# Dense attention output stage on eight NeuronCores: centred projection weights, norms without a mean, serial block loads

**Trace summary.** The page is one execution under the profiler, slowest core; times in us unless marked ns, Lnnn a source line. Parts: engine busy times, 40 slices in busy tenths (PEclk is TensorE's granted clock), DMA queues, the critical chain, the costliest instruction groups (busy, mean ns, idle before and its releaser), DMA issues. The chain is left out here.

```text
span 2715.4 us, 29865 instructions; the slowest of 8 cores (2698.8 to 2715.4 us)
## 1 busy us (share of the span) xinstructions
PE 2186.6 (81%) x9921; PEld 861.0 (32%) x10120; DVE 1003.7 (37%) x1367; ACT 1122.0 (41%) x1260; POOL 164.3 (6%) x167
## 2 busy tenths in 40 slices
PE   4899999999856337887899899987886999999820
PEld 1322222222222113332344344433332444444300
DVE  2223332323214656654423222146555223221155
ACT  3577879888922214554222022025564121111120
POOL 2000000000002430000000000000000000000000
PEclk9999999999978759998999999998998999999965
DMA  8000000000051150000244644320000443444315
GB/s 116 8 9 9 1 9 9 9 1 1 1 155 62 45 110 1 1 1 16 48 77 70 105 70 78 68 68 1 1 1 16 78 74 65 74 72 75 54 48 199
DMA packets 46785, 129.43 MB, mean 48 GB/s; under 512 B 11168, under 2 KB 15520, under 8 KB 44720
## 3 DMA queue, kind: packets, MB, share of 16 engines
q0 software_dynamic: 28656, 89.47, 20.1%
q1 hardware_dynamic: 17984, 38.04, 4.0%
HBM read 200.11 MB, written 16.78 MB: 80 GB/s over the span
## 5 line engine op out<-in xcount | busy, mean ns | idle before, releaser
L753 ACT ACTIVATE PTbuf<-psD,negb 128x1024 bf16<-128x1024 f32 x512 | 547.9, 1117 | 95.8 <-PE psD L636 94.9
L1567 PE MATMUL psF<-xhat,w1b 128*128 128x512 bf16 x1378 | 333.6, 382 | 30.2 <-DMA w1b<-w1t 13.8
L1587 PE MATMUL psF<-Gbuf,w2b 128*128 128x512 bf16 x1379 | 312.2, 387 | 18.4 <-DMA w2b<-w2t 16.9
L1571 PE MATMUL psF<-xhat,w1b 128*128 128x512 bf16 x1320 | 315.3, 379 | 1.3
L1695 DVE SCALAR_TENSOR_TENSOR Gbuf<-psF,s_b1i,gel 128x512 bf16<-128x512 f32 (+1 forms) x176 | 132.1, 751 | 478.0 <-ACT gel L1634 462.2
L1634 ACT ACTIVATE gel<-psF,s_b1i 128x512 bf16<-128x512 f32 x168 | 115.4, 687 | 466.5 <-PE psF L1571 466.5
L652 PE MATMUL psD<-PTbuf,vTM 128*128 128x512 bf16 x982 | 293.6, 388 | 5.0 <-issue 3.8
L636 PE MATMUL psD<-x_res 64*128 64x512 bf16 x1024 | 201.8, 388 | 25.5 <-ACT PTbuf L753 16.8
L1567 PEld LDWEIGHTS psF<-xhat,w1b 128*128 128x128 bf16 x1408 | 137.4, 98 | 201.1 <-issue 43.0
L1587 PEld LDWEIGHTS psF<-Gbuf,w2b 128*128 128x128 bf16 x1408 | 139.5, 99 | 190.8 <-issue 30.9
L1571 PEld LDWEIGHTS psF<-xhat,w1b 128*128 128x128 bf16 x1344 | 131.4, 98 | 158.8 <-issue 0.3
(11 more groups left out here) (234 smaller groups left out, 2212.4 us busy)
## 6 DMA issues: line engine op xcount, KB each, us to landing
w1b<-w1t POOLq DMA_DIRECT2D x84, 512.0 KB, 5.1
w2b<-w2t POOLq DMA_DIRECT2D x32, 704.0 KB, 6.8
x_res<-xq SPq DMA_DIRECT2D x4, 2048.0 KB, 27.0
xsave<-x_res SPq DMA_DIRECT2D x4, 2048.0 KB, 7.5
xo<-xsave SPq DMA_DIRECT2D x4, 2048.0 KB, 12.1
yT<-tmpo SPq DMA_DIRECT2D x4, 2048.0 KB, 7.7
wkvA<-wkvh POOLq DMA_DIRECT2D x6, 1024.0 KB, 21.6
x_res<-xq POOLq DMA_DIRECT2D x4, 1024.0 KB, 30.2
```

Source lines behind the costliest of these rows:

```text
L753: sc.activation(pt[:, sl:sl + 2, :], pb[:, 2 * (gi % 2):2 * (gi % 2) + 2, :], AF.Exp, bias=negb[:, gi // 16:gi // 16 + 1], scale=0.125).th ...
L1567: mm = pe.matmul(pb[:, sg, :], w1b[:, jp, ci, 0:128], xh[:, ci, o:o + QB], start=(ci == 0), stop=(ci == 7))
L1571: mm = pe.matmul(pb[:, 2 + sg, :], w1b[:, jp, ci, 128:256], xh[:, ci, o:o + QB], start=(ci == 0), stop=(ci == 7))
L1587: mm = pe.matmul(pb[:, bank, :], w2b[:, fp, j, :], G[:, j, o:o + QB], start=(j == 0), stop=(j == NJ - 1))
```

**Starting point.**

| what | value |
|---|---|
| time, median of 3 runs | 2731.86 us (2715.82 to 2734.58) |
| the profiled execution | 2716.91 us; its slowest core spans 2715.4 us |
| stage after the dense attention | 768.8 to 979.6 us |
| granted TensorE clock, 910-940, 940-970, 970-1000 us | 0.67, 0.56, 0.50 |
| granted TensorE clock, 1250-1930 us (feed-forward 0 and local attention 1) | 0.95 |
| TensorE busy in 1250-1930 and 1930-2560 us | 604.56 and 578.17 us |
| TensorE busy, one projection group of 8 matmuls at full clock, start to start | 1.73 us (797.15, 798.87, 800.60) |
| ScalarE eviction of one group (L913) | 0.69 us |
| ScalarE square of 128x2048 (L921) | 1.89 us |
| ScalarE Ln (L388), then Exp (L390), 128x512 | 0.72 and 0.63 us |
| VectorE square of 128x512 bf16 (L809) | 0.425 us |
| VectorE operation on 128x512 in f32 (L379, L382) | 0.69 us |
| `x_res<-xq`, four loads at once, issue to landing (median) | 27.0 us |
| `xsave<-x_res`, one block, issue to landing (median) | 7.5 us |
| `w1b<-w1t`, issue to landing (median); one tile's matmuls last | 5.1 us; 6.9 us |
| `wkvA<-wkvh`, issue to landing (median) | 21.6 us |
| TensorE waits for DMA `w1b<-w1t`, 1300-2000 us | 12.4 us, once |
| dense attention, 665-770 us: ScalarE, VectorE busy | 86.31, 27.86 us |
| output phase, start to start of a block's statistics | 15.1 us (2587.05, 2602.12) |

**Reference program.**

```python
x = L0_attn_x                                  # (8, 2048, 1024) f32
x = x + ln(attn(ln(x)))                        # dense attention, 16 heads of 64, then proj_w, proj_b
x = x + ln(ffn2(ln(x)))                        # outer residual around a stack of depth 2
# attn(h):  softmax(q k^T / 8) v @ proj_w.T + proj_b
# ffn2(x), twice:
#   h = shift_token(x); q, k, v = split(h @ wqkv)    # half the features shifted by one token
#   x = x + local_attention(rotary(l2norm(q)), rotary(l2norm(k)), v) @ wo   # windows of 512
#   h = ln(shift_token(x)) * g + b
#   a, g = split(h @ w1 + b1); x = x + (a * gelu(g)) @ w2 + b2              # hidden size 2730
```

**Change tried.** The projection weights are loaded in f32 during the last head pair of the dense attention, into the part of x's buffer that is free by then, and VectorE subtracts from each row its mean over the output features (`centre_vector`, eight times) while it writes the bf16 `wP`. The bias is centred alike. The projected block then has mean zero over the features, and no mean is taken or subtracted. The mean of x, which the prologue left in `stat_m`, is subtracted from x as its block arrives, so the sum is centred too and its second norm needs the squares alone. `xsave` thus holds x without its mean; the means go to DRAM (`mx`), and the output phase puts them back through `mz`. The statistics of a block are put between the projection groups of the next one. GpSimd does no arithmetic in the stage; VectorE does all of it. Blocks of x are loaded one after another, and after the third GpSimd issues layer 0's q, k, v weights. Layer 1's are issued singly at tiles 6, 10 and 14 of the second half. All these tiles now lie in one arena of SBUF with fixed offsets, and `vTM` has its pair axis first.

```diff
+def carve(ar, off, shape, dt):
...
+    v = ar[:, off // 2:off // 2 + (n if dt == BF16 else 2 * n)]
...
+    b.mx = ap(nc.dram_tensor("mx", [128, NT], BF16, kind="Internal"))
...
-    return vTM[:, kt, 4 * half:4 * half + 4, 0:3:2, :]
+    return vTM[:, 4 * half:4 * half + 4, kt, 0:3:2, :]
...
+            if blk == 28:
+                sp.wait_ge(S("qk_mm").h, S("qk_mm").at((7, 7)))
+                sp.dma_start(out=b.wPf, in_=b.projP[:, :, :]).then_inc(S("ld_wp").h, S("ld_wp").tick("wp", 16))
...
-            mm = pe.matmul(pb[:, 4 + ph, :], vTM[:, k, p, ph:ph + 2, :].rearrange("p a d -> p (a d)"),
+            mm = pe.matmul(pb[:, 4 + ph, :], vTM[:, p, k, ph:ph + 2, :].rearrange("p a d -> p (a d)"),
...
+    def centre_vector(ve, c):
+        if c == 0:
+            ve.wait_ge(S("ld_wp").h, S("ld_wp").at("wp"))
+            ve.wait_ge(S("av_mm").h, S("av_mm").at(12 * 16 - 1))
+        ve.reduce_sum(b.wsum[:, c:c + 1], b.wPf[:, c, :], axis=AX.X).then_inc(S("wp_c").h, S("wp_c").tick((c, 0)))
+        ve.wait_ge(S("wp_c").h, S("wp_c").at((c, 0)))
+        ve.tensor_scalar(b.wsum[:, c:c + 1], b.wsum[:, c:c + 1], -1.0 / 1024, None, ALU.mult).then_inc(
+            S("wp_c").h, S("wp_c").tick((c, 1)))
+        ve.wait_ge(S("wp_c").h, S("wp_c").at((c, 1)))
+        ve.tensor_scalar(wP[:, c, :], b.wPf[:, c, :], b.wsum[:, c:c + 1], None, ALU.add).then_inc(
+            S("wp_c").h, S("wp_c").tick((c, 2)))
...
+            if p == 7 and s >= 31 and s % 4 == 3:
+                if s < 63:
+                    centre_vector(ve, s // 4 - 7)
...
-def dense_post_phase(nc, S, b, oT, wP, attb, cast2, psq, pb):
...
+def dense_post_phase(nc, S, b, oT, wP, attb, psqA, psqH, pb, extra):
     def xr(qb, c0, c1):
         return b.x[:, c0:c1, qb * QB + 1:qb * QB + 513]
 
+    def mean_x(qb, n):
+        return bc(b.stm[:, qb * QB:(qb + 1) * QB], n)
+
+    def rstd_x(qb, n):
+        return bc(b.str_[:, qb * QB:(qb + 1) * QB], n)
+
     def gpsimd(gp):
-        gp.dma_start(out=wP[:], in_=b.projP[:, :, :]).then_inc(S("ld_wp").h, S("ld_wp").tick("wp", 16))
...
+        gp.wait_ge(S("ld_x2").h, S("ld_x2").at(2))
+        extra(gp, 0)
+        extra(gp, 1)
+        extra(gp, 2)
 
     def sync(sp):
...
+        for q in range(NQB):
+            w = S("ld_x%d" % q)
+            if q:
+                sp.wait_ge(S("ld_x%d" % (q - 1)).h, S("ld_x%d" % (q - 1)).at(q - 1))
+            sp.dma_start(out=xr(q, 0, 8), in_=b.xq[q]).then_inc(w.h, w.tick(q, 16))
+        sp.dma_start(out=b.mx, in_=b.stm[:]).then_inc(S("st_mx").h, S("st_mx").tick("mx", 16))
+        for q in range(NQB):
+            s0, s1 = S("st_xs%d" % q), S("st_xt%d" % q)
+            sp.wait_ge(S("x_att").h, S("x_att").at((q, 0)))
+            sp.dma_start(out=b.xsave[q, :, 0:4, :], in_=xr(q, 0, 4)).then_inc(s0.h, s0.tick(q, 16))
+            sp.wait_ge(S("x_att").h, S("x_att").at((q, 1)))
+            sp.dma_start(out=b.xsave[q, :, 4:8, :], in_=xr(q, 4, 8)).then_inc(s1.h, s1.tick(q, 16))
+        sp.wait_ge(S("st_mx").h, S("st_mx").at("mx"))
 
     def bias_tensor(pe):
-        pe.wait_ge(S("ld_wp").h, S("ld_wp").at("wp"))
         pe.wait_ge(S("bv_cast").h, S("bv_cast").at("bv"))
         for f in range(8):
             for ci in range(8):
                 mm = pe.matmul(pb[:, 7, f:f + 1], wP[:, ci, f * 128:f * 128 + 128], b.bv16[:, ci:ci + 1],
                                start=(ci == 0), stop=(ci == 7))
...
+        pe.matmul(pb[:, 6, 0:1], b.c_on[:], b.bps[:, 0:1], start=True, stop=False)
+        pe.matmul(pb[:, 6, 0:1], b.c_on[:], b.bps[:, 1:2], start=False, stop=True).then_inc(
+            S("bp_mm").h, S("bp_mm").tick("all"))
+
+    def proj_tensor(pe, q, f):
+        n = q * 8 + f
+        if n >= 4:
+            pe.wait_ge(S("att_ev").h, S("att_ev").at(n - 4))
+        for ci in range(8):
+            mm = pe.matmul(pb[:, n % 4, :], wP[:, ci, f * 128:f * 128 + 128], oT[:, ci, q * QB:(q + 1) * QB],
+                           start=(ci == 0), stop=(ci == 7))
+        mm.then_inc(S("p_mm").h, S("p_mm").tick(n))
+
+    def att_tensor(pe, q):
+        if q >= 2:
+            pe.wait_ge(S("lnvar").h, S("lnvar").at(("A", q - 2)))
+        for c in range(8):
+            pe.wait_ge(S("sq_a").h, S("sq_a").at(8 * q + c))
+            mm = pe.matmul(pb[:, 4 + q % 2, :], b.c_on[:], psqA[:, c, :], start=(c == 0), stop=(c == 7))
+        mm.then_inc(S("sumsq").h, S("sumsq").tick(("A", q)))
+
+    def h2_tensor(pe, q):
+        if q >= 2:
+            pe.wait_ge(S("lnvar").h, S("lnvar").at(("H", q - 2)))
+        elif q == 0:
             pe.wait_ge(S("bpe").h, S("bpe").at("all"))
...
+        for c in range(8):
+            pe.wait_ge(S("sq").h, S("sq").at(("H", q, c // 4)))
+            mm = pe.matmul(pb[:, 6 + q % 2, :], b.c_on[:], psqH[:, c, :], start=(c == 0), stop=(c == 7))
+        mm.then_inc(S("sumsq").h, S("sumsq").tick(("H", q)))
 
     def tensor(pe):
         bias_tensor(pe)
...
+        for q in range(NQB):
+            for f in range(8):
+                proj_tensor(pe, q, f)
+                if f == 0 and q:
+                    att_tensor(pe, q - 1)
+                if f == 2 and q >= 2:
+                    h2_tensor(pe, q - 2)
+        att_tensor(pe, 3)
         h2_tensor(pe, 2)
...
         h2_tensor(pe, 3)
 
...
+    def ln_scalar(sc, k, ps, lnv, rstd):
+        sc.wait_ge(S("sumsq").h, S("sumsq").at(k))
+        sc.activation(lnv, ps, AF.Ln, bias=b.s_cf[:, 0:1], scale=1.0 / 1024).then_inc(
+            S("lnvar").h, S("lnvar").tick(k))
+        sc.wait_ge(S("lnvar").h, S("lnvar").at(k))
+        sc.activation(rstd, lnv, AF.Exp, scale=-0.5).then_inc(S("rstd").h, S("rstd").tick(k))
+
+    def att_ln(sc, q):
+        if q:
+            sc.wait_ge(S("att_nrm").h, S("att_nrm").at((q - 1, 1)))
+        ln_scalar(sc, ("A", q), pb[:, 4 + q % 2, :], b.sqm[:], b.st2r[:])
+
+    def h2_ln(sc, q):
+        ln_scalar(sc, ("H", q), pb[:, 6 + q % 2, :], b.sqm2[:], b.str_[:, q * QB:(q + 1) * QB])
+
+    def h2_square(sc, q, h):
+        if q and h == 0:
+            sc.wait_ge(S("sumsq").h, S("sumsq").at(("H", q - 1)))
+        sc.wait_ge(S("x_att").h, S("x_att").at((q, h)))
+        sc.activation(psqH[:, 4 * h:4 * h + 4, :], xr(q, 4 * h, 4 * h + 4), AF.Square).then_inc(
+            S("sq").h, S("sq").tick(("H", q, h)))
 
     def scalar(sc):
         sc.wait_ge(S("bpe").h, S("bpe").at("all"))
...
+        for q in range(NQB):
+            for f in range(8):
+                n = q * 8 + f
+                sc.wait_ge(S("p_mm").h, S("p_mm").at(n))
+                if f == 0 and q >= 2:
+                    sc.wait_ge(S("x_att").h, S("x_att").at((q - 2, 1)))
+                sc.activation(attb[:, q % 2, f, :], pb[:, n % 4, :], AF.Identity, bias=b.s_bpe[:, f:f + 1]).then_inc(
+                    S("att_ev").h, S("att_ev").tick(n))
+                if f == 1 and q:
+                    att_ln(sc, q - 1)
+                if f == 3 and q >= 2:
+                    h2_ln(sc, q - 2)
+                if f in (5, 7) and q:
+                    h2_square(sc, q - 1, (f - 5) // 2)
+        att_ln(sc, 3)
+        h2_ln(sc, 2)
+        h2_square(sc, 3, 0)
+        h2_square(sc, 3, 1)
+        h2_ln(sc, 3)
+
+    def sub_vector(ve, q):
+        ve.wait_ge(S("ld_x%d" % q).h, S("ld_x%d" % q).at(q))
+        ve.tensor_tensor(xr(q, 0, 8), xr(q, 0, 8), mean_x(q, 8), ALU.subtract).then_inc(
+            S("x_sub").h, S("x_sub").tick(q))
+
+    def att_vector(ve, q, h):
+        at = attb[:, q % 2, 4 * h:4 * h + 4, :]
+        ve.wait_ge(S("rstd").h, S("rstd").at(("A", q)))
+        ve.tensor_tensor(at, at, bc(b.st2r[:], 4), ALU.mult).then_inc(S("att_nrm").h, S("att_nrm").tick((q, h)))
+        ve.wait_ge(S("att_nrm").h, S("att_nrm").at((q, h)))
+        ve.wait_ge(S("x_sub").h, S("x_sub").at(q))
+        ve.tensor_tensor(xr(q, 4 * h, 4 * h + 4), xr(q, 4 * h, 4 * h + 4), at, ALU.add).then_inc(
+            S("x_att").h, S("x_att").tick((q, h)))
+
+    def scale_vector(ve, q):
+        ve.wait_ge(S("rstd").h, S("rstd").at(("H", q)))
+        ve.wait_ge(S("st_xs%d" % q).h, S("st_xs%d" % q).at(q))
+        ve.tensor_tensor(xr(q, 0, 4), xr(q, 0, 4), rstd_x(q, 4), ALU.mult).then_inc(S("x_new").h, S("x_new").tick((q, 0)))
+        ve.wait_ge(S("st_xt%d" % q).h, S("st_xt%d" % q).at(q))
+        ve.tensor_tensor(xr(q, 4, 8), xr(q, 4, 8), rstd_x(q, 4), ALU.mult).then_inc(
+            S("x_new").h, S("x_new").tick((q, 1)))
 
     def vector(ve):
         ve.memset(b.x[:, :, 0:1], 0.0).then_inc(S("x_zero").h, S("x_zero").tick("x"))
+        ve.reduce_sum(b.bpf[:, 0:1], b.s_bp[:], axis=AX.X).then_inc(S("bp_sum").h, S("bp_sum").tick(0))
+        ve.wait_ge(S("bp_sum").h, S("bp_sum").at(0))
+        ve.tensor_copy(b.bps[:, 0:1], b.bpf[:, 0:1]).then_inc(S("bp_sum").h, S("bp_sum").tick(1))
+        ve.wait_ge(S("bp_sum").h, S("bp_sum").at(1))
+        ve.tensor_tensor(b.bps[:, 1:2], b.bpf[:, 0:1], b.bps[:, 0:1], ALU.subtract).then_inc(
+            S("bv_cast").h, S("bv_cast").tick("bps"))
```

(131 more changed lines are left out.)

147 lines of the change are left out of this document (13 added, 134 removed).

**Estimate beforehand.** The prediction took a serial chain of norms to bound the old stage and VectorE to pace the new one's later blocks. Gains of 115 and 20 us less 6 lost gave 129 us, so 2602 us, range 2578 to 2625.

**After the run.** Run time went down by 4.8%.

The changed kernel takes 2594.04 us (median of four runs, 2593.02 to 2595.0) against 2723.84 us (2715.4 to 2734.58): a ratio of 0.9521, 95% interval 0.9477 to 0.9565, 130 us less by the medians. The runs before scatter more than those after: two of them took about 2733 us and two about 2716. The profiled executions (2716.91 and 2594.30 us) differ by 122.6 us, and five later executions of the kernel before took 2713.91 to 2716.70 us, so 122 us is the better figure for the gain.

The account below looks back on a forecast made before the run.

Parts of the forecast that it names:

- Means: Stage after the dense attention: no engine is full over its 210.8 us; after a weight wait, serial norms set the pace.
- Order of the steps: Same stage, per block: TensorE needs about 17.3 us, VectorE 19.3 us, about 20 with gaps; VectorE paces the later blocks.
- Pace of VectorE: Same stage: three passes at 4.5 us, squares 3.4 and bf16 product 2.3 make 19.3 us per block, pacing later blocks.
- The step that failed: Stage after the dense attention: blocks take 34 and 40 us, the tail 20; it ends near 96 us, gaining 115.
- The two engines: Old stage: VectorE and GpSimd take turns over x; without GpSimd, 2.83 us for 128x2560 scales to 4.5 for 128x4096.
- Early weights: Stage after the dense attention: weights are ready before it, so projection starts about 2.5 us in, not 22.5.
- centring fits where VectorE is mostly idle: Centring the projection weights is some 20 us of VectorE work and fits where VectorE is mostly idle.
- Local attention 0: Behind the stage: the first V group is finished after about 14 us instead of 34, gaining 20 us.
- Feed-forward 0: In the feed-forward, the one wait of 12.4 us becomes three shorter ones, about even.
- The output phase: Two small VectorE operations per block join the output phase's serial chain: 6 us lost.
- The total: Whole kernel: 115 + 20 - 6 = 129 us gained, so about 2602 us.
- The clock: TensorE at 0.80 instead of 0.95 over 1183 busy us: 220 us lost, end near 2820; slower by over 1%: chance 0.01.

**Why the prediction was nearly right, and where it erred.**

The main cause of the gain is the stage after the dense attention, which fell from 207.7 to 108.0 us, 99.7 of the 122.6 us by which the two profiled executions differ. The largest part of that, 51.2 us, is the work on the two norms' means, which stood on a serial chain. Kernels that hold only a part of the change split it, each step measured against the one above:

| stage with | us | step |
|---|---|---|
| everything as before | 207.7 | |
| no means taken or subtracted | 156.5 | -51.2 |
| and VectorE alone over x | 147.9 | -8.6 |
| and the new order: statistics between the next block's projections, steps by half block, x's mean subtracted on arrival | 115.1 | -32.8 |
| and projection weights ready (and centred) | 96.5 | -18.6 |
| and the local attention's weights loaded inside (the changed kernel) | 108.0 | +11.5 |

- Means. The prediction said that the old stage is a serial chain of norms in which no engine is full. With the means alone left out, the stage loses 51.2 us, half of the stage's gain. They were expensive because their operations stood on that chain: in the old kernel the additions of the last two blocks start 32.0 us apart (908.92 and 940.88), in which VectorE, the busiest engine, is busy 24.2 us, and 13.7 us of these are the means' operations. Leaving them out gave 12.8 us per block. What replaces them is not free, but off that chain: centring the weights takes VectorE 16.9 us in the dense attention, and subtracting x's known mean one pass of 4.42 us per block, whose cost is inside the 32.8 us of the new order.
- Order of the steps. The prediction counted the work of TensorE and of VectorE on a block as running side by side, so that only the longer of the two sets the pace. In the old order, even without means and with VectorE alone, ScalarE and then TensorE wait until a whole block has been added to x (5.79 us of wait for ScalarE at 863.65 us of that run). The new order took another 32.8 us off the stage. It comes with work by half block and with x loaded block by block, which no run separates; no engine waited for x when its four loads were issued at once.
- Pace of VectorE. It was said that VectorE, at 4.5 us for each of three passes and about 20 us per block, sets the pace, so the stage ends at 96 us. A pass took 4.42 us, and with the local attention's weights out of the stage it lasted 96.5 us. There x's mean is subtracted from the four blocks at 779.99, 792.44, 808.17 and 827.51 us: the last step is 19.3 us long, as summed. TensorE is busy without a gap from 792 to 824 us (32.0 of 32 us) and waits for VectorE's squares, 1.98 and 3.52 us, only behind that. So VectorE sets the pace of the last blocks, as forecast, with TensorE close behind. The mechanism and its size were right, but only for a stage without those weights.
- The step that failed is the end of the stage near 96 us: it was 108. The sum put the load of the local attention's weights inside the stage (6 MB read) at nothing, without a reason. But the DMA engines are full from 802 to 834 us (share 1.00, and 0.59 in 800 to 832 without those weights), and the first store of x's first block, issued 3 us behind the weights, holds up VectorE by 9.98 us, since x may not be scaled in place before it is stored. Moving those weights back to their own phase gave the 11.5 us and took the wait away. The Trainium skill, page "DMA: Bandwidth & Descriptors", section "Queues, rings and completion order", has each DMA engine go round robin between its queues packet by packet; the trace agrees in so far as the 1 MB stores take 5.0 us (median) when the weights are loaded elsewhere, and 9.0 us (median) and up to 30.1 us when they are in flight.
- The two engines. It was read off the old trace that VectorE and GpSimd take turns: 2.83 us for VectorE's 5 chunks beside 5.77 for GpSimd's 3 that begin with them, and 5.56 where VectorE comes second. These are the lines of the kernel before:

```profile
880.27 2.83 DVE L973 TENSOR_TENSOR x_res<-x_res,stat_m 128x2560 f32<-128x2560 f32 x1 [1.71 <-ACT stat_r L390]
880.30 5.77 POOL L843 TENSOR_TENSOR x_res<-x_res,stat_m 128x1536 f32<-128x1536 f32 x1 [6.39 <-ACT stat_r L390]
883.20 5.56 DVE L976 TENSOR_TENSOR x_res<-x_res,stat_r 128x2560 f32<-128x2560 f32 x1
```

With GpSimd out, the old kernel's stage became 10.5 us shorter (8.6 once the means were out) though VectorE did 60% more in each pass over x. The Trainium skill, page "SBUF — State Buffer", section "SBUF: two separate sides", says that a VectorE instruction with two SBUF inputs and a GpSimd one that reads SBUF exclude each other for the whole instruction; the trace agrees, 4.43 us for all 8 chunks on VectorE alone against 5.8 from the first start to the last end when shared.
- Early weights. Starting the projections at 2.5 us instead of 22.5 was counted as 20 us. It is worth 18.6 us with the local attention's weights outside, and 13.5 with them inside, where a later start meets a shorter wait for the store (5.32 instead of 9.98 us). That centring fits where VectorE is mostly idle was right: without it the dense attention lasts 663.3 us, with it 663.4. The 2.0 us by which this phase is longer than before are not the centring's, and no run shows what they are.
- Local attention 0 was to gain 20 us from weights that have arrived. It gained 20.8, within 1 us of the forecast, and lost 22.5 again when they were loaded at its start. That is more than the 11.5 us that they cost in the stage: as placed, the early load is worth about 11 us in all.
- Feed-forward 0 was called even; it is 6.3 us shorter. The mis-sized term is the wait for the `w1` tiles in this phase. It was to become three shorter ones, about even in sum; it became six of at most 1.3 us, 4.6 us together for 12.4 before. No run separates this part; the four kernels with layer 1's weights issued singly have this phase at 496.6 to 498.5 us, the four with them issued together at 504.5 to 505.1.
- The output phase was to lose 6 us by two small operations on its serial chain, and lost 3.7. The operations take 0.63 and 0.69 us, so 5.3 us for four blocks, and the chain of the four blocks' statistics did become 5.2 us longer (61.9 to 67.1 us). The rest of the phase, in which the results are formed and stored, became 1.5 to 1.8 us shorter, which was not forecast and of which no run shows the cause.
- The total, 2602 us forecast and 2594.04 measured, is closer than its terms, and that is luck. The forecast took 129 us off 2731.86, the median known then, which lies 15 us over the profiled execution of the same kernel (2716.91). Between the profiled executions the gain is 122.6 us, 6 less than forecast. The stage ended 12 us too late for the sum, and the dense attention and feed-forward 1 each lost 2 us that were not foreseen; against this, feed-forward 0 gained 6.3 us, and the output phase lost 2.3 less and local attention 0 gained 0.8 more than forecast.
- The clock, named as the way to a slower end, did not fall: in the two profiled executions the mean granted clock of the cores is 0.923 to 0.931 after and 0.909 to 0.914 before. Feed-forward 1 is 2.4 us longer, of which no run shows the cause.

**What to carry to other kernels.**

In a stage where no engine is full, count the operations on the chain of one block, not the engines' busy time: what can be moved to the weights (a mean that becomes zero by construction) leaves the chain, and here 12.8 us per block with it. Statistics of one block belong between the matmuls of the next. Two engines that only take turns over a memory are no faster than one. A prefetch that nobody waits for still has a price if a store that somebody waits for is issued behind it (here 11.5 us, for 22.5 us won in the next phase): add up the bytes in flight around every transfer that gates a buffer.

**What the runs showed of the hardware.**

- An operation over SBUF on GpSimd and one on VectorE with two SBUF inputs did not overlap in the kernel before. Whichever started second showed about its own time plus the other's rest: VectorE 5.56 us where it needs 2.83, and an operation on 128x512 that takes 0.69 us elsewhere showed 2.82 at 930.35 us, beside a GpSimd multiplication that began at 927.45 us. No run has GpSimd's time alone.
- Stores from SyncE, issued a few us behind GpSimd's loads of 6 MB (as read), took up to 30.1 us for 1 MB each, and the issue instruction of one of them itself lasted 8.15 us, where it lasts 0.36 to 0.39 us without those loads.
- The granted clock was 0.50, the lower level of 1.2 GHz, around the end of the old stage (970 to 1000 us), where TensorE was busy 3.57 of 30 us, and 0.95 in 802 to 834 us of the new one, where it was busy 25.38 of 32.
